# First loads from one queue in order of need, and five tiles of chunk zero ahead of chunk one

**Profiler page.** The page is one execution under the profiler, slowest core; times in us unless marked ns, Lnnn a source line. Parts: engine busy times, 40 slices in busy tenths (PEclk is TensorE's granted clock), DMA queues, the critical chain, the costliest instruction groups (busy, mean ns, idle before and its releaser), DMA issues.

```text
span 736.2 us, 9194 instructions
## 1 busy us (share of the span) xinstructions
PE 699.1 (95%) x3411; PEld 323.4 (44%) x3411; DVE 365.8 (50%) x662; ACT 239.8 (33%) x266; POOL 55.4 (8%) x171
## 2 busy tenths in 40 slices
PE   0885999999999999999999999999999999999997
PEld 0642444444444444444444444444444444444443
DVE  3568443966554655655323566767432432432201
ACT  3642629945641443442104284401111101101000
POOL 1113000010110110110000000000010110110000
PEclk9996999999999999999999999999999999999999
DMA  7899879005583965966542463004242232232311
GB/s 284 256 336 233 211 280 327 16 1 86 143 215 101 226 163 127 222 164 170 122 136 85 102 229 115 1 0 69 47 108 48 74 105 45 78 103 39 88 57 58
DMA packets 126917, 96.98 MB, mean 132 GB/s; under 512 B 104224, under 2 KB 104224, under 8 KB 122912
## 3 DMA queue, kind: packets, MB, share of 16 engines
q1 hardware_dynamic: 124640, 90.20, 45.5%
q10 hardware_dynamic: 2240, 6.29, 2.3%
HBM read 54.53 MB, written 16.78 MB: 97 GB/s over the span
## 4 chain that ended last, share of the span: by engine, by line
PE 91%; DMA 6%; SPq 1%; ACT 1%; ACTq 0%; issue 0%; DVE 0%
PE Y L697 60%; PE Y L670 28%; DMA KW<-in_ctx 2%; PE corr L686 2%; DMA A1T<-XT 2%; DMA stage<-in_ctx 1%; DMA par<-in_L_xattn_x_zp 1%; SPq L251 0%; ACT XT L540 0%; SPq L264 0%; ACTq L577 0%; ACTq L480 0%; SPq L288 0%; ACT cq L501 0%; ACT XT L501 0%
## 5 line engine op out<-in xcount | busy, mean ns | idle before, releaser
L697 PE MATMUL Y<-KW,XT 128*128 128x512 fp8e4 x2048 | 443.3, 379 | 0.0
L697 PEld LDWEIGHTS Y<-KW,XT 128*128 128x128 f16 x2048 | 197.9, 98 | 238.0
L670 PE MATMUL Y<-A,A1T 128*128 128x512 bf16 x1024 | 227.6, 384 | 15.1 <-DMA A1T<-XT 13.1
L670 PEld LDWEIGHTS Y<-A,A1T 128*128 128x128 bf16 x1024 | 100.6, 99 | 139.6 <-issue 17.0
L926 DVE SCALAR_TENSOR_TENSOR X<-Y,par,X 128x512 f32<-128x512 f32 (+1 forms) x64 | 48.0, 750 | 207.2 <-PE Y L697 207.2
L565 ACT ACTIVATE hl<-X,w 128x512 f16<-128x512 f32 (+1 forms) x64 | 51.7, 809 | 230.3 <-DMA XT<-hl 143.0
L794 DVE BATCH_NORM_STATS2 bn<-X 128x6 f32<-128x512 f32 (+1 forms) x128 | 78.9, 678 | 2.0 <-issue 1.6
L919 DVE SCALAR_TENSOR_TENSOR X<-Y,par,X 128x512 f32<-128x512 f32 x64 | 47.3, 744 | 43.5 <-PE Y L670 43.5
L941 DVE TENSOR_TENSOR hl<-xn,hl 128x512 f16<-128x512 f32 x64 | 44.3, 692 | 44.4 <-ACT hl L565 42.9
L551 ACT ACTIVATE a<-uq,par 128x512 bf16<-128x512 uint8 x32 | 23.0, 720 | 129.1 <-DVE uq L827 123.8
L501 ACT ACTIVATE cq<-stage,par 128x1024 uint8<-128x1024 f32 x44 | 52.1, 1226 | 12.9 <-DVE A L861 11.3
(11 more groups left out here) (51 smaller groups left out, 167.5 us busy)
## 6 DMA issues: line engine op xcount, KB each, us to landing
stage<-in_ctx SPq DMA_DIRECT2D x44, 512.0 KB, 5.9
out<-X SPq DMA_DIRECT2D x15, 1024.0 KB, 4.5
X<-in_x SPq DMA_DIRECT2D x12, 1024.0 KB, 6.7
KW<-in_ctx SPq DMA_DIRECT2D x16, 512.0 KB, 5.7
X<-in_x ACTq DMA_DIRECT2D x4, 1024.0 KB, 9.6
KW<-in_L_ffn_kernel SPq DMA_DIRECT2D x2, 2048.0 KB, 11.4
stage<-in_ctx ACTq DMA_DIRECT2D x4, 512.0 KB, 8.2
XT<-hl SPq DMA_TRANSPOSE x64, 3.2
```

The lines of the kernel that those rows point to most:

```text
L670: last = nc.tensor.matmul(Y[y % 4][:, :], A1T[:, t, m, :], A2[:, C % 2, t, :], start=(t == 0), stop=(t == KT - 1))
L697: last = nc.tensor.matmul(Y[q % 4][:, :], XT[:, p, t // UK, h, t % UK, :], KW[:, t, q * W:(q + 1) * W], start=(t == 0 and h == 0), stop=(t ...
```

**Old kernel.**

| what | value |
|---|---|
| median of three runs | 737.4 us (734.48 to 738.8) |
| the profiled execution | 738.03 us, its span 736.2 us |
| TensorE busy | 699.1 us (95%), 3411 matmuls |
| VectorE busy | 365.8 us (50%) |
| ScalarE busy | 239.8 us (33%) |
| DMA | 96.98 MB, mean 132 GB/s |

**Reference program.**

```python
# x (2, 1024, 2048) f32, ctx (2, 2048, 2048) f32, kernel (2048, 2048) bool
def fake_quant(x, s, z):
    return (jnp.clip(jnp.round(x / s + z), 0, 255) - z) * s
x = x + tanh(g_xattn) * (fake_quant(layernorm(x), s1, z1) @ fake_quant(ctx, s2, z2))
h = layernorm(x)
h = concatenate([h[..., :1638], -4.0 * h[..., 1638:]], axis=-1)
x = x + tanh(g_ffn) * scale * (h @ kernel)
```

**Change tried.** The scales and zero points now come on SyncE's queue, ahead of x tiles 0 and 1. ScalarE's queue issues, before ScalarE computes anything, context granules 0 to 7, x tiles 2 to 7 and granules 8 to 11, which makes 18 loads; granules 12 to 15 and 16 to 23 are issued later, between its computations. SyncE's queue then holds only the eight turns until granule 24. TensorE takes the column sums of chunk zero first, then five row tiles of chunk zero, and then alternates the two chunks. ScalarE's order, VectorE's order and the warm-up matmuls are rearranged to match.

```diff
--- before.py
+++ after.py
@@ -172,8 +172,8 @@
         half = MT // 2
 
 
-        first_groups = [(0, 0), (0, 1), (1, 0), (1, 1), (0, 2), (1, 2), (0, 3), (1, 3), (0, 4), (0, 5), (1, 4),
-                        (0, 6), (1, 5), (0, 7), (1, 6), (1, 7)]
+        first_groups = [(0, 0), (0, 1), (0, 2), (0, 3), (0, 4), (1, 0), (0, 5), (1, 1), (0, 6), (1, 2),
+                        (0, 7), (1, 3), (1, 4), (1, 5), (1, 6), (1, 7)]
 
         def g1(b, c, m):
 
@@ -280,32 +280,14 @@
                     .then_inc(xt_turned[q % 2], 16)
 
 
+            for i, t in ((S1, x1_scale), (S2, x2_scale), (Z1, x1_zp), (Z2, x2_zp)):
+                sp.dma_start(pc(i), t.rearrange("(a b) -> a b", a=1).broadcast_to([P, 1])).then_inc(scale_in, 16)
             load_x(0)
-
-            sp.wait_ge(scale_in, 16 * 4)
             load_x(1)
             for i, t in ((GA, g_attn), (GF, g_ffn), (KS, kw_scale)):
                 sp.dma_start(pc(i), t.rearrange("(a b) -> a b", a=1).broadcast_to([P, 1])).then_inc(gain_in, 16)
-            for g in range(4, 8):
-                load_ctx(g)
-            turn_tile(0)
-            load_ctx(8)
-            load_ctx(9)
-            load_x(2)
-            load_ctx(10)
-            turn_tile(1)
-            for g in range(11, 16):
-                load_ctx(g)
-            load_x(3)
-
-            for L in (2, 3, 4):
+            for L in range(MT):
                 turn_tile(L)
-            load_ctx(16)
-            load_ctx(17)
-            for L in (5, 6, 7):
-                turn_tile(L)
-                load_ctx(2 * L + 8)
-                load_ctx(2 * L + 9)
             for g in range(24, 28):
                 load_ctx(g)
             load_kw(0)
@@ -476,11 +458,24 @@
 
         @block.scalar
         def _(act):
-            for i, t in ((S1, x1_scale), (S2, x2_scale), (Z1, x1_zp), (Z2, x2_zp)):
-                act.dma_start(pc(i), t.rearrange("(a b) -> a b", a=1).broadcast_to([P, 1])).then_inc(scale_in, 16)
-            for g in range(4):
-                act.dma_start(stage[:, g], ctx_t[0, :, g * GK:(g + 1) * GK, 0:W]).then_inc(ctx_arrived[g], 16)
-
+            def load_first(g):
+
+                if g >= ROUND:
+                    act.wait_ge(c_scaled, g - ROUND + 1)
+                c, j = divmod(g, NG)
+                arrived = far_arrived[g % ROUND - NEAR] if in_far(g) else ctx_arrived[g % NEAR]
+                act.dma_start(staged(g), ctx_t[0, :, j * GK:(j + 1) * GK, c * W:(c + 1) * W]).then_inc(arrived, 16)
+
+            def load_x(m):
+
+                act.dma_start(X[:, m, :], x_t[0, m]).then_inc(x_first[m], 16)
+
+            for g in range(NG):
+                load_first(g)
+            for m in range(2, MT):
+                load_x(m)
+            for g in range(NG, ROUND):
+                load_first(g)
             act.wait_ge(scale_in, 16 * 4)
             act.wait_ge(recip_ready, 1)
 
@@ -572,29 +567,31 @@
                     nc.scalar.activation(KW[:, t, :], kw_u8[:, t, :], ACT.Copy, scale=kw_factor(t),
                                          saturate=False).then_inc(kw_ready, 1)
 
-            def load_x(m):
-
-                act.dma_start(X[:, m, :], x_t[0, m]).then_inc(x_first[m], 16)
-
-
-            scale(0, 1, 2, 3, 4)
+            scale(0, 1, 2, 3)
             act.wait_ge(gain_in, 16 * 3)
             nc.scalar.activation(par[:, TA:TF + 1], par[:, GA:GF + 1], ACT.Tanh).then_inc(tanh_ready, 1)
             act.wait_ge(center_ready, 1)
             tile_center(0)
-            scale(5, 6, 7, 8)
+            scale(4, 5)
             tile_center(1)
-            scale(9, 10, 11, 12, 13, 14, 15)
-            load_x(4)
-            tile_center(2)
-            load_x(5)
-            load_x(6)
-            load_x(7)
-            for L in range(3, MT):
+            scale(6, 7)
+            for g in range(ROUND, ROUND + NEAR):
+                load_first(g)
+            for L in range(2, 5):
                 tile_center(L)
+            scale(8)
+            tile_center(5)
+            scale(9, 10)
+            tile_center(6)
+            scale(11, 12)
+            tile_center(7)
+            for g in range(ROUND + NEAR, 2 * ROUND):
+                load_first(g)
+            scale(13, 14, 15)
             scale(*range(16, 28))
+            convert_kw(*range(0, 8))
             quantized(3)
-            convert_kw(*range(0, KT - 4))
+            convert_kw(*range(8, KT - 4))
             for q in range(NC):
                 hi(0, 0, q, 0)
                 convert_kw(KT - 4 + q)
@@ -701,21 +698,18 @@
 
 
 
-            WARM = {(0, 1): 85, (1, 0): 40}
-
             def keep_warm(n):
 
                 for _ in range(n):
                     nc.tensor.matmul(corr[:, NC - 1, 0:P], ones[:, :], ones[:, :], start=True, stop=True)
 
-            pe.wait_ge(*a2(4))
-            keep_warm(110)
+            pe.wait_ge(*a2(6))
+            keep_warm(60)
+            column_sums(0)
             for c, m in first_groups:
-                if (c, m) in WARM:
-                    keep_warm(WARM[c, m])
                 product1(0, c, m)
-                if (c, m) in ((1, half - 1), (1, MT - 1)):
-                    column_sums(0 if m < half else 1)
+                if (c, m) == (1, 0):
+                    column_sums(1)
             for b in range(B):
                 for c in range(2 if b == 0 else 0, NC):
                     for m in range(MT):
@@ -969,36 +963,29 @@
 
             stats_of(0)
             centers()
-            centered(0, 1, 2, 3)
+            centered(0, 1)
+            stats_of(1)
             tile_round(0)
-            stats_of(1)
+            centered(2, 3)
+            tile_round(1)
+            gains()
             centered(4, 5, 6, 7)
-            tile_round(1)
-            centered(8, 9)
+
+            taken = {2: 0, 3: 1, 4: 1, 5: 1, 6: 1, 7: 1}
+            done = 0
             stats_of(2)
-            gains()
-            for L in range(2):
-                row_beta(L, L, L)
-            centered(10, 11)
-            tile_round(2)
-            centered(12, 13, 14, 15)
-            row_beta(2, 2, 0)
-            stats_of(3)
-            stats_of(4)
-            take1(0, 0, 0)
-            take1(0, 0, 1)
-
-            taken = {3: 1, 4: 2, 5: 2, 6: 1, 7: 0}
-            done = 2
-            for L in range(3, MT):
+            for L in range(2, MT):
+                if L + 1 < MT:
+                    stats_of(L + 1)
                 tile_round(L)
-                if L + 2 < MT:
-                    stats_of(L + 2)
-                if L > 3:
-                    row_beta(L - 1, L - 1, (L - 1) % 2)
+                row_beta(L - 2, L - 2, L % 2)
+                if L >= 5:
+                    centered(2 * L - 2, 2 * L - 1)
                 for c, m in first_groups[done:done + taken[L]]:
                     take1(0, c, m)
                 done += taken[L]
+            centered(14, 15)
+            row_beta(6, 6, 0)
             row_beta(7, 7, 1)
             for c, m in first_groups[done:]:
                 take1(0, c, m)
```

**Forecast.** TensorE was taken to bound the kernel from 64.3 us on, so only the head before could give time: 38 us lost instead of 50.5, less 2 us for a colder clock, about 10.5 us gained, giving 727 us, range 715 to 743.

**Effect.** Run time went up by 3.0%.

The changed kernel took 758.81 us (758.17 to 759.49, four runs) beside 737.07 us for the kernel before: a ratio of 1.0298, 95% interval [1.0266, 1.0330]. The prediction of 727 us (715 to 743) missed on the wrong side.

A forecast was written before the change was run, and what follows sets the result against it.

The forecast's parts named there:

- The walk through ScalarE's order: Head, ScalarE: first scale near 13 us, granule 7 quantized near 30 us, granule 15 near 60 us, after tile centres and load issues.
- The cost of the 18 issues: Start of ScalarE's order: 18 loads issued first at 0.61 us each, 11 us in all, its first scale 2 us later.
- The strongest rival: ScalarE's queue takes only part of the 18 loads and holds ScalarE 20 us or more: about 745 us; slower 0.18.
- 13.6 us for a turn beside bulk loads: Head, turned tiles: turns at this time each beside bulk loads would put tiles 2 to 4 near 48 to 52 us.
- Five tiles of chunk zero first: Head, TensorE: chunk zero's column sums and five groups fill about 31 to 52 us; seven units, 24.2 us, done near 62 us.
- The form of the sum: Head loss is when TensorE's waits end less its work done: 50.5 us before, 38 us forecast.
- Slack behind the head: After TensorE's early waits: what follows has slack, as chunks two and three come well before their groups.

**Why the prediction was wrong.**

The main cause is the order in which ScalarE scales the granules of chunk one. The changed kernel puts them, one or two at a time, between the centres of tiles 4 to 7. ScalarE and VectorE then wait for each other in turn, and TensorE, which has chunk one's first group as its sixth, creeps behind them until 95.8 us. With those eight scales moved in one row ahead of tile 2, and so ahead of the issue of eight more loads as well, and nothing else altered the kernel took 746.4 us instead of 758.8 us: 12.4 of the 21.7 us.

- **The walk through ScalarE's order.** The prediction put the last granule of chunk one near 60 us, 47 us after the first scale at 13 us. In the trace the first scale is at 33.2 us and the last granule is done at 94.7 us, 61.5 us later. The walk added ScalarE's own durations and took VectorE's work between two tiles (statistics 2.5 us, rounding 1.3 us, a result taken 0.74 us) as free. Each centre waits for a rounding, each rounding stands behind VectorE's wait for a scale, and each scale stands behind a centre. The step from one rounding to the next that was 6.05 us with the scales out of the way took 8.86 us. The walk also had tiles 2 to 4 turned near 48 to 52 us; TensorE's groups on them started at 63.33, 67.40 and 72.08 us. Against the kernel before, this step failed most. The Trainium skill, page "PSUM — Partial Sum Buffer", section "Engine vs sequencer instructions", says that the queues of ScalarE and VectorE are strict first in, first out; the trace agrees: granule 9 was scaled at 72.35 us, right behind a centre that had waited for VectorE, though ScalarE had stood idle for 1.50 us before that centre.
- **The cost of the 18 issues.** The prediction priced them at 0.61 us each, 11 us, from four issues near the start of the kernel before. They took 31 us (0.75 to 31.77 us): sixteen took 0.5 to 1.4 us each, and two held ScalarE for 7.13 and 10.60 us. The strongest rival named this hold, with 745 us. It came, but it was not the main loss. With the new loads under the old orders the kernel took 743.6 us, 6.0 us over before; with all of chunk one scaled and centred early, the same loads cost 3.6 us (747.1 against 743.5 us). The eight later issues ahead of the last three scales add 2.9 us, within the 12.4 us of above: with the three scales put ahead of them the kernel took 755.9 us. The Trainium skill, page "DMA: Bandwidth & Descriptors", section "Issuing engines are not separate DMA queues", says that the time a sequencer needs to start a DMA is usually small beside the DMA. Here that does not hold for every issue: the last of the 18 took 10.60 us, of the 23.2 us from its start to its landing. The measurement decides.
- **Why a 22 us late ScalarE costs so little.** By the time it starts, most data is there, and turns are quick (4.3 us at the median). With the last four of the 18 loads issued later, ScalarE started 12.9 us earlier, but the kernel gained only 5.5 us (753.4 us): the first turn took 20.7 us beside the loads, and TensorE's first group started at 50.3 instead of 55.0 us. The prediction's 13.6 us for a turn beside bulk loads was the right kind of term; in the change itself the loads were nearly over when the first turn was issued at 42.4 us. The Trainium skill, page "DMA: Bandwidth & Descriptors", section "Queues, rings and completion order", says that each DMA engine serves its queue rows in turn, packet by packet. By that rule the turns share the engines with ScalarE's loads even from another queue; the 20.7 us agree in direction, and the taking of turns itself no run here shows.
- **Five tiles of chunk zero first.** The prediction counted it as pure gain: seven units (groups or column sums) done instead of four. The count was right, seven by 95.8 us. But with chunk one scaled and centred early and the loads as before, the kernel still took 743.5 us, 6.0 us over before and 16.5 us over the forecast. TensorE stood 22.8 us with three units done where the old order had four. VectorE's new order is in this 6.0 us too: it takes tile 3's statistics ahead of tile 2's rounding, and in this kernel VectorE stood idle for 12.0 us until x tile 3 had come, so that tile 2 was rounded at 51.35 instead of 42.89 us. The two were not parted. That a tile costs VectorE 4.7 us and a group TensorE 3.45 us speaks against using each new tile only once; what this alone costs is not shown.
- **The sum.** Over the kernel before, each step undone in turn: all new orders with the loads as before and chunk one early +6.0, eighteen loads at once +3.6, VectorE's part of chunk one no longer early -0.8 (within the spread of the runs), chunk one's scales interleaved and behind issues +12.4. That is 21.2 us of 21.3; the steps lie on one path from kernel to kernel, so they add up by construction. On another path, the new loads first (+6.0 us, 743.6 us) and then the new orders, the orders cost 15.2 us. On both paths the orders are the larger part. Against the forecast of 727 us the miss is 31.8 us, and the largest part of it, 16.5 us, is the gain that the new orders did not bring even with chunk one early and the loads as before: no kernel timed here was faster than the kernel before.
- **The form of the sum**, the time at which TensorE waits no more less what it has done, held: it gives 21.1 us of the 21.7 us.
- **Slack behind the head** held: from 100 to 240 us TensorE was busy for 139.5 of 140 us.

What stays open: what the new orders cost, interleaving and all, without the late start. The kernel with its loads put back took 759.9 us, but there four x loads had gone ahead of those of tiles 2 and 3, and the turn of tile 1 held SyncE's queue for 16.7 us, so it can't be read as the orders alone. Open too is what holds single issues of a burst.

**What to carry to other kernels.**

When two engines feed each other in program order, walk both together: a step costs the longest loop through both, and work that depends on nothing (here eight scales) belongs ahead of the first operation that waits, not between waits. Don't price a burst of load issues by its first ones: here two of eighteen held the engine for 17.7 of 31 us. Keep such bursts off an engine whose next computation others wait for. Before counting units that a new order can do early, compare the pace at which its inputs come with the pace at which it uses them up.

**What the hardware showed that was not expected.**

- In a burst of 18 load issues on ScalarE's queue, sixteen took 0.5 to 1.4 us each, and two took 7.13 us (the tenth) and 10.60 us (the last), while the DMA engines moved about 406 GB/s between 15 and 30 us. With the old compute orders the last four issues took 13.22 us together, against 13.23 us.
- With x tiles 4 to 7 loading from ScalarE's queue, issuing one turn held SyncE's queue for 16.7 us.
- A transposing DMA on the other queue took 20.7 us beside that backlog and 4.2 us at best.
- SyncE's issues slowed as well: three loads of one number each took 1.08, 1.18 and 1.07 us, against 0.43 us each in the kernel before.
